# The sum over slots in three attention passes on TensorE in PSUM, and one-hot work in units of 16 pairs

## What was changed

The sum over the five slices leaves VectorE's `tensor_reduce`: TensorE multiplies each slice by the identity and adds them in PSUM, where `acc` now lies in two alternating banks; `prod` is double-buffered. For those banks the one-hot work gives up four of its eight: it runs in units of 16 pairs, two units after each tile, with its buffers half as large. The loads of `chunk0` and `group0` are replaced by running registers.

```diff
-PAIRS = 32
+PAIRS = 16
 QUADS = PAIRS // 4
+UNITS = CH // PAIRS
...
-        prod = s.sb("prod", [P, J + 1, VB])
-        acc = s.sb("acc", [P, VB])
+        prod = s.sb("prod", [P, 2, J + 1, VB])
+        acc = s.ps("acc", [P, 2, 512])
...
-            def add_up():
-                return dve.tensor_reduce(acc[:, :], prod[:, :, :].rearrange("p s c -> p c s"), AX.X, ALU.add)
...
+            def weigh_sum(g):
+                dve.wait_ge(added, g + 1)
+                last = c.go(dve.tensor_tensor(by_head(weighed(g)[:, J:J + 1, :]), by_head(total(g + 1)),
...
-                    weighed = weigh_sum()
+                    rescaled = weigh_sum(g - 1)
                     c.until(scored)
                     highest = take_maximum()
-                    c.until(weighed)
-                    add_up()
+                    c.until(rescaled)
+                    dve.sem_inc(sum_weighed, 1)
                     c.until(highest)
                     off_maximum()
...
+        @block.tensor
+        def _(pe):
+            hold = Hold(pe, pt)
+
+            def add_group(g):
+                hold(ga.used, g + 1 + RING)
+                for j in range(J):
+                    pe.matmul(flat2(total(g)), k.ident[:, :], flat2(weighed(g)[:, j:j + 1, :]), start=(j == 0),
+                              stop=False)
+                hold(sum_weighed, g + 1)
+                pe.matmul(flat2(total(g)), k.ident[:, :], flat2(weighed(g)[:, J:J + 1, :]), start=False,
+                          stop=True).then_inc(added, 1)
...
+    def act_weigh(self, act, again):
+        take(act, self.col_free)
+        self.act_fetch(act, again)
+        for b in range(QUADS):
+            take(act, self.marked[b])
+            for i in range(4 * b, 4 * b + 4):
+                last = act.activation(self.hot_lo[:, i, :], self.hot_lo[:, i, :], ACT.Copy,
+                                      scale=self.wt[:, i:i + 1])
+            last.then_inc(self.built[b], 1)
+
+    def act_tile(self, act, t):
+        n = self.chunks(act, t)
+        row = self.row.value()
+        for u in self.units:
+            if u != self.units[0]:
+                self.act_store(act, t, u - 1)
+            with act.Fori(0, n) as i:
+                self.act_weigh(act, ((row + 1 + (i + 1) % n) if u != self.units[-1] else (row + 2 + i))
+                               .with_bounds(min_val=0, max_val=EROWS + T + 1))
+        self.row.advance(n)
...
-                       lambda s2: DenseRows(k, s2, turned, dense, 0 if elu else 1), spill)
+                       lambda s2: DenseRows(k, s2, turned, dense, (0, 1) if elu else (2, 3)), spill)
```

More of the change, by code:

```diff
@@ L864, in tiles_loop, with __init__, value, advance @@
     return bounds
+class Running:
+    def __init__(self, k, eng, largest):
+        self.eng, self.largest, self.reg = eng, largest, eng.alloc_register(k.name("running"))
+        eng.reg_mov(self.reg, 0)
+    def value(self):
+        return self.eng.snap(self.reg, min_val=0, max_val=self.largest)
+    def advance(self, n):
+        self.eng.reg_add(self.reg, self.reg, n)
 class DenseRows:
-    def __init__(self, k, s, turned, dense, half):
-        self.k, self.turned, self.half = k, turned, half
-        self.cells = dense.rearrange("(t s h i a b) o -> t s h a i (b o)", s=2, h=2, i=PAIRS, a=CH, b=P)
+    def __init__(self, k, s, turned, dense, units):
+        self.k, self.turned, self.units = k, turned, units
+        self.cells = dense.rearrange("(t s h i a b) o -> t s h a i (b o)", s=2, h=UNITS, i=PAIRS, a=CH, b=P)
         self.col = s.sb("col", [P, 2, CH])
@@ L886, in chunks @@
     def chunks(self, eng, t):
-        n = eng.value_load(self.k.chunks[0:1, ds(t, 1)], min_val=1, max_val=EROWS)
-        c0 = eng.value_load(self.k.chunk0[0:1, ds(t, 1)], min_val=0, max_val=EROWS)
-        return c0, n
+        return eng.value_load(self.k.chunks[0:1, ds(t, 1)], min_val=1, max_val=EROWS)
     def dve_begin(self, dve):
@@ L898, in dve_tile @@
         k, c = self.k, Chain(dve, self.ch)
[L899 to L921, removed]
@@ new lines, in dve_tile @@
+        shape = [P, 4, P]
+        n = self.chunks(dve, t)
+        for u in self.units:
+            part = slice(u * PAIRS, (u + 1) * PAIRS)
+            with dve.Fori(0, n):
+                take(dve, self.col_in, 16)
+                for b in range(QUADS):
+                    take(dve, self.used[b])
+                c.go(dve.tensor_copy(self.wt[:, :], self.col[:, 1, part]))
+                c(dve.tensor_copy(self.num[:, 0, :], self.col[:, 0, part]))
+                dve.sem_inc(self.col_free, 1)
+                c(dve.tensor_single_scalar(self.num[:, 1, :], self.num[:, 0, :], 7, ALU.arith_shift_right))
+                c(dve.tensor_single_scalar(self.num[:, 0, :], self.num[:, 0, :], P - 1, ALU.bitwise_and))
+                c.go(dve.tensor_copy(self.lo[:, :], self.num[:, 0, :]))
+                c(dve.tensor_scalar(self.hi[:, :], self.num[:, 1, :], k.upper[:, 0:1], None, ALU.add))
+                for b in range(QUADS):
+                    four = slice(4 * b, 4 * b + 4)
+                    ramp = k.ramp[:, :].unsqueeze(1).broadcast_to(shape)
+                    dve.tensor_tensor(self.hot_hi[:, four, :], self.hi[:, four].unsqueeze(2).broadcast_to(shape),
+                                      ramp, ALU.is_equal)
+                    dve.tensor_tensor(self.hot_lo[:, four, :], self.lo[:, four].unsqueeze(2).broadcast_to(shape),
+                                      ramp, ALU.is_equal).then_inc(self.marked[b], 1)
+                c(dve.drain())
+                c.reset()
@@ L923, in dve_end, with pe_begin, pe_tile @@
     def dve_end(self, dve):
         dve.wait_ge(self.col_in, 16)
-    def pe(self, pe):
+    def pe_begin(self, pe):
         pe.wait_ge(self.nil_ready, 1)
-        with pe.Fori(0, T) as t:
-            c0, n = self.chunks(pe, t)
+    def pe_tile(self, pe, t):
+        n = self.chunks(pe, t)
+        for u in self.units:
             for b in range(QUADS):
@@ L933, in pe @@
                           skip_group_check=True)
-            with pe.Fori(c0, c0 + n):
+            with pe.Fori(0, n):
                 for b in range(QUADS):
@@ L948, in act_begin @@
     def act_begin(self, act, spill):
+        self.row = Running(self.k, act, EROWS + T)
         self.act_fetch(act, 1)
@@ L954, in act_begin, with act_store @@
             act.dma_start(spill[x], self.stage[x * CH:(x + 1) * CH, 0, :]).then_inc(self.stage_out, 16)
[L956 to L969, removed]
+    def act_weigh(self, act, again):
+        take(act, self.col_free)
+        self.act_fetch(act, again)
+        for b in range(QUADS):
+            take(act, self.marked[b])
[6 more added lines that the diff above has]
+        row = self.row.value()
+        for u in self.units:
+            if u != self.units[0]:
[4 more added lines that the diff above has]
+        self.row.advance(n)
+    def act_store(self, act, t, u):
         take(act, self.full)
@@ L977, in act_store @@
         for x in range(2):
-            act.dma_start(self.cells[ds(t, 1), x, self.half, :, :, :].rearrange("t a i b -> (t a) i b"),
+            act.dma_start(self.cells[ds(t, 1), x, u, :, :, :].rearrange("t a i b -> (t a) i b"),
                           self.stage[x * CH:(x + 1) * CH, :, :]).then_inc(self.stage_out, 16)
@@ L995, in attention_pass @@
         warm = s.sb("warm", [P, 1])
-        prod = s.sb("prod", [P, J + 1, VB])
-        acc = s.sb("acc", [P, VB])
+        prod = s.sb("prod", [P, 2, J + 1, VB])
+        acc = s.ps("acc", [P, 2, 512])
         rden, newmax = s.sb("rden", [P, heads]), s.sb("newmax", [P, heads])
         work = extra(s)
-        ch, e_ready, p_ready = (k.sem(x) for x in ("atchain", "e_ready", "p_ready"))
+        ch, e_ready, p_ready, sum_weighed, added, pt = (k.sem(x) for x in (
+            "atchain", "e_ready", "p_ready", "sum_weighed", "added", "at_pt"))
         rows_of = beside(s) if beside is not None else None
@@ L1004, in attention_pass, with total, weighed @@
         block.sync(ga.sync)
-        if rows_of is not None:
-            block.tensor(rows_of.pe)
         def by_head(ap):
             return ap.rearrange("p s (h c) -> p s h c", h=heads)
+        def total(g):
+            return acc[:, ds(g % 2, 1), 0:VB]
+        def weighed(g):
+            return prod[:, ds(g % 2, 1), :, :].rearrange("p q s c -> p (q s) c")
         @block.vector
@@ L1014, in _ @@
             dve.sem_inc(ga.used, RING)
+            dve.sem_inc(added, 1)
             if rows_of is not None:
                 rows_of.dve_begin(dve)
-            bounds = tiles_loop(k, dve)
+            first_group = Running(k, dve, GMAX)
             def weigh_rows(g):
                 dve.wait_ge(p_ready, g + 1)
-                dve.tensor_tensor(by_head(prod[:, 0:J, :]), by_head(ga.group(g)[:, :, 0:VB]),
+                dve.tensor_tensor(by_head(weighed(g)[:, 0:J, :]), by_head(ga.group(g)[:, :, 0:VB]),
```

(51 more changed lines are left out.)

## The program it belongs to

```
# graph attention (twice), 4 heads of 32
e     = leaky_relu(alpha_s[src] + alpha_d[dst], 0.2)
e_exp = exp(e - segment_max(e, dst)[dst])
alpha = e_exp / (segment_sum(e_exp, dst)[dst] + 1e-16)
out   = segment_sum(h[src] * alpha[:, :, None], dst) + bias
# neighbour sum
feat_neigh = segment_sum(edge_weight[:, None] * x[src], dst)
# attention, 8 heads of 16
w   = einsum('ehd,ehd->eh', q[dst], k[src])
ex  = exp(w - segment_max(w, dst)[dst])
agg = segment_sum(ex / (segment_sum(ex, dst)[dst] + 1e-16) * v[src], dst)
```

## Baseline

| | |
|---|---|
| time, median of 3 runs | 13903.37 us (13903.3 to 13906.42) |
| the profiled execution's own time | 13900.72 us |
| its span | 13899.1 us |
| busy VectorE (DVE) | 8365.0 us (60%) |
| busy GpSimd (POOL) | 7288.4 us (52%) |
| busy TensorE (PE) | 3841.5 us (28%) |
| busy ScalarE (ACT) | 2972.6 us (21%) |
| granted TensorE clock, 2000 to 3000 us (first graph-attention pass) | 0.61 of full speed |
| granted TensorE clock, 8500 to 9500 us (third pass) | 0.50 of full speed |
| gathers of the third pass (L820, kv_table, 1712) | 1734.3 us busy, 509.2 us own issue before them |
| the sum over slots (L1034, all three passes, 1284) | 1710.3 us busy, 1332 ns each |

### Profiler output for the unedited kernel

How to read it: one execution, slowest core, us unless ns; L and a number is a source line. 1 busy time by engine, 2 the same in 40 slices (tenths; PEclk the granted TensorE clock), 3 DMA queues, 4 the chain that set the end, 5 groups by cost and what they waited for, 6 DMA issues and landing times. The chain is left out here.

```text
span 13899.1 us, 141143 instructions
## 1 busy us (share of the span) xinstructions
PE 3841.5 (28%) x15399; PEld 2284.1 (16%) x15400; DVE 8365.0 (60%) x19005; ACT 2972.6 (21%) x8231; POOL 7288.4 (52%) x7734
## 2 busy tenths in 40 slices
PE   2011122233312222233861000000422222229673
PEld 1001122222211222222431000000211111112221
DVE  7663677777657777774024777777533333346785
ACT  0410233333313333331000000000000000007693
POOL 0103777666467776660004777777137777760132
PEclk9999556566656566666985555555655555559996
DMA  0011344444324444442632444444123333337572
GB/s 2 10 21 30 79 93 96 96 99 99 90 61 93 97 95 100 93 99 93 258 139 53 107 106 106 106 106 106 30 66 105 106 105 106 106 99 244 183 218 89
DMA packets 1268796, 1386.52 MB, mean 100 GB/s; under 512 B 501892, under 2 KB 938986, under 8 KB 1255816
## 3 DMA queue, kind: packets, MB, share of 16 engines
q0 software_dynamic: 276128, 650.85, 19.3%
q1 hardware_dynamic: 500200, 404.68, 10.1%
q10 hardware_dynamic: 492416, 330.48, 8.2%
HBM read 1009.64 MB, written 375.70 MB: 100 GB/s over the span
## 5 line engine op out<-in xcount | busy, mean ns | idle before, releaser
L820 POOL DMA_INDIRECT ring<-gat_table,index x3424 | 3276.8, 957 | 1426.7 <-issue 1004.4
L820 POOL DMA_INDIRECT ring<-kv_table,index x1712 | 1734.3, 1013 | 531.4 <-issue 509.2
L820 POOL DMA_INDIRECT ring<-b_table,index x1712 | 1615.5, 944 | 599.2 <-issue 518.1
L1034 DVE TENSOR_REDUCE acc<-prod 128x132 f32<-128x660 f32 (+1 forms) x1284 | 1710.3, 1332 | 5.1
L1022 DVE TENSOR_TENSOR prod<-ring,p 128x528 f32<-128x528 f32 (+1 forms) x1284 | 921.3, 718 | 627.9 <-ACT e L1096 602.3
L938 PE MATMUL pairs<-hot_lo,hot_hi 128*128 128x128 f32 x6272 | 948.1, 325 | 1242.9 <-ACT hot_lo L965 1242.5
L1094 ACT ACTIVATE p<-x 128x20 f32<-128x20 f32 (+1 forms) x1284 | 286.7, 223 | 4344.7 <-DVE x L1040 4333.0
L965 ACT ACTIVATE hot_lo<-hot_lo,wt 128x128 f32<-128x128 f32 x3136 | 927.7, 387 | 1003.7 <-remote 985.9
L938 PEld LDWEIGHTS pairs<-hot_lo,hot_hi 128*128 128x128 f32 x6272 | 923.3, 239 | 1295.5 <-issue 1294.1
L932 PE MATMUL pairs<-nil 128*128 128x512 bf16 x784 | 390.1, 600 | 2266.9 <-ACT dstage L974 2220.2
L1922 PE MATMUL e<-r,fc 128*128 128x512 f32 x1712 | 894.6, 627 | 287.3 <-ACT r L1934 136.0
(11 more groups left out here) (343 smaller groups left out, 8129.4 us busy)
## 6 DMA issues: line engine op xcount, KB each, us to landing
tb<-kept SPq DMA_DIRECT2D x856, 256.0 KB, 3.0
dense_weights<-dstage ACTq DMA_DIRECT2D x196, 1024.0 KB
mat<-dense_weights SPq DMA_DIRECT2D x98, 1568.0 KB, 6.2
kept<-tb ACTq DMA_DIRECT2D x432, 256.0 KB, 2.2
ring<-gat_table,index POOLq DMA_INDIRECT x3424
running<-run POOLq DMA_DIRECT2D x432, 64.0 KB, 2.9
ring<-kv_table,index POOLq DMA_INDIRECT x1712
ring<-b_table,index POOLq DMA_INDIRECT x1712
```

Of the source, the lines that this page charges most:

```text
L820: pool.indirect_dma_start(self.ring[:, at, :], None, self.table, bass.IndirectOffsetOnAxis(self.index[:, at:at + 1], 0)).then_inc(self.g_s ...
L1034: return dve.tensor_reduce(acc[:, :], prod[:, :, :].rearrange("p s c -> p c s"), AX.X, ALU.add)
```

## Measured

The edit cost 1.5% of the run time.

| | before | after |
|---|---|---|
| time, median | 13,903.33 us (8 runs) | 14,107.75 us (7 runs) |
| ratio to before, 95% interval | | 1.015 [1.0139, 1.0161] |
| span of the profiled execution | 13,899.1 us | 14,117.6 us |
| busy VectorE | 8365.0 us | 7012.6 us |
| busy TensorE | 3841.5 us | 6487.6 us |

The kernel is slower by 204 us, although VectorE has 1352 us less to do. Nearly all of it lies ahead of the third pass, in the two graph-attention passes: of the 218.5 us between the two profiled executions 204.8 have passed when the third pass begins, and 13.5 come after its end. The third pass takes 2253 us in both kernels: GpSimd's gathers set it (1734.8 us busy there after, 1734.3 before), and the 500 us that VectorE won in it became waiting.

A forecast was written before the change was run, and what follows sets the result against it. The VectorE and ScalarE chain, slower than GpSimd's gathers, was taken to bound the two graph-attention passes. Winning 5 to 9 us a tile, losing 3 to 6, net about 2 on 98 tiles, some 200 us, gave 13,700 us (13,470 to 13,980).

The forecast's parts named there:

- The chain of VectorE and ScalarE: In the two graph-attention passes, claimed slower than GpSimd's gathers beside it: 47.9 us a tile against 43.8 us.
- The units' loss: One-hot work after each tile: store, wait for TensorE and fetch of columns come twice, in series; 3 to 6 us lost.
- the third pass would win nothing to 30 us: Third pass: GpSimd busy or issuing 2243 of some 2300 us, so a gain of nothing to 30 us.
- The sum for a tile before: VectorE and ScalarE, old kernel: about 7.8 groups at 3.09 us plus 23.5 us from copies to next exponentials, 47.9 us.
- 1.9 to 2.4 us a group, 5 to 9 us a tile won: Group loop of the graph-attention passes: estimated group time without VectorE's reduction, and the gain per tile from that.
- the five products as a rate, 2.1 us, partly hidden: TensorE, each group: five identity products replace the reduction, at 0.428 us each about 2.1 us, partly hidden.
- The way to the other side: Slower case: TensorE at 1.2 GHz, 2.4 us a group; store landings make ScalarE's chain 32 us; about 14,170 us; slower: 0.20.

## Looking back

### Why the prediction was wrong

I forecast 13,700 us and a range that ended at 13,980 us; the kernel takes 14,108 us.

**The main cause of the slowdown is that the one-hot work now runs in two units of 16 pairs.** With that alone, and the reduction left on VectorE, the kernel took 14,278.5 us, 367 us more than before. The sum on TensorE is no loss: it gives some 163 us of that back. But it needs PSUM, and one-hot work of 32 pairs held all eight banks, so it could not stay as it was; whether giving up two banks instead of four would cost less was not tried. The Trainium skill, "PSUM — Partial Sum Buffer", section "Specifications (TRN2)", gives eight banks of 512 fp32 values a partition; no run here shows the limit, but the old tile of 8 x 512 fp32 fits it exactly.

These are times of whole kernels. Up to the beginning of the third pass, in the profiled executions, the units cost 437 us and the sum gives back 233 us: with the units alone the third pass, which has no one-hot work, ran 61 us shorter, for a reason that no run shows. The net, 204 us, is the same both ways.

**What held.** The chain of VectorE and ScalarE, and not the gathers, set the passes: GpSimd's wait for the weighing went 401.6 us before, 583.1 us after, 803.4 us with the units alone, 140.4 us with the sum left out, in the order of the times. The units' loss, forecast as 3 to 6 us a tile, was 3.7 us by the kernels' times and 4.5 us by the passes. That the third pass would win nothing to 30 us held as well: it takes 2253 us as before, on GpSimd. The sum for a tile before had a slip that moves little: 7.8 groups at 3.09 us and 23.5 us make 47.6 us and not 47.9, and 856 groups on 98 tiles are 8.73 a tile.

**The step that failed: "1.9 to 2.4 us a group, 5 to 9 us a tile won".** The sum on TensorE won 1.7 us a tile (163 us on 98 tiles), or 2.4 us by the passes alone. Over all tiles the mean distance of two groups went from 3.20 us only to 2.93 us. Two things filled the place of the reduction:

- Issue, some 0.3 to 0.5 us a group over the 1.9 us that I had hoped for. With the products and their waits taken out a group that nothing else holds still takes 2.37 us in the first pass and 2.24 in the second: inside the forecast, but near its upper end. While the 1.32 us reduction ran, VectorE's waits, signals, register sums and branch at the loop's end passed unseen behind it. Now the loop holds only short instructions, and up to 0.67 us before the scores and 0.19 us before the weighing show as issue. The Trainium skill, "Advanced Engine Details and Errata", section "Sequencer Loop", has the sequencer put engine instructions into a queue and run control instructions itself; the trace agrees, with 27 us of issue before the scores where the reduction stands in the loop and 390 us where it doesn't. Part of it is new work: the alternating buffers of `prod` and `acc` need addresses, and in one group of each trace VectorE's sequencer shows 10 register, semaphore and branch instructions after (0.84 us) against 6 before (0.55 us). How much is uncovered and how much is new was not separated.
- TensorE. I priced the five products as a rate, 2.1 us, partly hidden, and left out where they queue. From first to last they take 1.4 us at the upper clock and 2.5 us at the lower. Most of VectorE's waiting for them is at the two ends of a tile: 259 us at the heads (2.6 us a tile), where the sum stands behind the previous tile's one-hot products and then 1.94 us more, in which TensorE's sequencer runs loop control and a register load and nothing is multiplied; and 178 us at the ends, 1.8 us a tile for the last sum. Inside the tiles, where the clock falls to its lower level for stretches, four products take 2.10 us in place of 1.14 and a group then waits 0.7 us, it is 89 us in all. With the products and waits out, the kernel took 13,708.7 us, 406 us less than the changed one: that is their price, against the some 569 us that the reduction's going is worth.

So the sum of the forecast was 5 to 9 us won less 3 to 6 lost a tile; measured by the kernels' times it was 1.7 won and 3.7 lost, by the passes 2.4 and 4.5.

**The way to the other side.** I had put it at 14,170 us, and the time came near it, but not by its mechanism: the clock stayed low only in stretches, groups took 2.93 us in the mean and not 2.4, and the units did not wait for the landing of their stores, which came at least 4.2 us before the copies that need the buffer. From ScalarE's copies to its next exponentials one tile took 27.5 us, not 32. That the number is near is luck.

**The units, looked into.** VectorE's 387 us wait for TensorE before the second unit is its longest new wait for another engine, and it is not the path: with buffers apart for the two units it vanished and the time stayed (14,101.6 us), because VectorE then waited for ScalarE. ScalarE's order is a part of it: beside the old reduction, with buffers apart and the second unit weighed ahead of the first one's store, the kernel took 14,241.4 us, 37 of the 367 us won (98 of 437 in the passes alone). The rest is that of a second round of preparation, fetch, weighing, product and store, in which now VectorE, now ScalarE is late; its split wasn't settled.

### What to carry to other kernels

Before moving work to an idle engine, count what the move needs as well: here PSUM banks, paid for by cutting neighbouring work into halves that cost more than the move won. A long instruction that is taken out of a loop can uncover the issue of everything around it, so the new period is not the old one less its duration; and an engine that does two jobs in order delays the one on the path by the tail of the other and by its own loop control between the two. Judge by all tiles, not by one, and look whether a stage that the edit doesn't touch has moved as well. A large wait in a row is worth a run before it is worth an explanation: the 387 us here could be removed with next to no effect.

### What the runs showed of the hardware that was not expected

- A group of short VectorE instructions, with nothing to wait for on another engine, had 0.67 us of issue at the loop's turn in the first pass, 0.55 us in the second, and 0.19 us before the weighing in both; behind a 1.32 us instruction the stretch before the scores showed 27 us in all over some 850 groups.
- Between TensorE's last one-hot product of a tile and its first product of the next sum lay 1.90 us or more at every change of tile, with loop control and a register load in it (0.30 us for the load itself).
- In one tile, with the same group loop running, TensorE was granted 1.00 of its clock from 2603 to 2611 us, 0.50 from 2611.4 to 2621.2 us, and 1.00 again from 2621.4 us; what turned it was not tried. In the third pass, with five products a group in it, the granted clock is 0.53 in the mean (0.50 before, without any).
- Each gather of the two passes took 957 ns before and 976 ns in the changed kernel: some 66 us of busy time over 3424 gathers, of which 50 us came back as less issue. It isn't the missing reduction alone: 975 and 976 ns in the two other kernels without it, but also 965 and 971 ns in the two that have it beside two units. In the third pass, which the units don't touch, a gather took 978 to 1038 ns from kernel to kernel.
